# Raw retrieved rows into the output product, and joint phases computed in the encoder stage

## The diff under test

Tokenizer: the row sum stands ahead of the second rotary product, and GpSimd's split of the encoder weights goes in six pieces into the last steps. Encoders: VectorE computes the joint phases of a unit after the next unit's values. Phasors: sines of the joint columns come first, the running sum excludes a tile by a constant of negative ones, and TensorE sums the output weights' columns, which VectorE then centres. Retrieval: ScalarE copies o unnormalised to y; statistics are taken from y one step later; the reciprocal deviation is multiplied in when the product is added to h.

```diff
                         nc.vector.stream_shuffle(rope_s[:, m], ps_z[m], [lane ^ 1 for lane in range(32)]).then_inc(z_moved, 1)
+                    if live(s, SCORE):
+                        p = s - SCORE
+                        dve.wait_ge(exp_done, p + 1)
+                        nc.vector.tensor_reduce(ssum[:, :], probs[:, (i - SCORE) % 2], AX_X, ALU.add).then_inc(sum_done, 1)
+                    if live(s, 0):
+                        m = i % 2
                         dve.wait_ge(z_moved, s + 1)
                         nc.vector.scalar_tensor_tensor(out=windows(rope_s[:, m]), in0=windows(rope_s[:, m]), scalar=qkb[:, 1, j:j + 1], in1=sin,
                                                        op0=ALU.add, op1=ALU.mult).then_inc(rope_done, 1)
                     if live(s, SCORE):
-                        p, m = s - SCORE, i - SCORE
-                        dve.wait_ge(exp_done, p + 1)
-                        nc.vector.tensor_reduce(ssum[:, :], probs[:, m % 2], AX_X, ALU.add).then_inc(sum_done, 1)
+                        p = s - SCORE
...
                         nc.gpsimd.tensor_tensor(qk_t[:, turn(i), j], rope_c[:, m], rope_s[:, m], ALU.add).then_inc(rope_added, 1)
+                    elif isinstance(s, int) and s < LAST + 3 * KC:
+                        low_encoder(s - LAST)
+                def low_encoder(piece):
+                    i, k = (0, piece // 2) if piece < 2 * KC else (1, piece - 2 * KC)
+                    half = NHID * P // 2
+                    cols = slice(piece % 2 * half, (piece % 2 + 1) * half) if i == 0 else slice(0, DIM)
+                    pool.wait_ge(enc_high, i + 1)
+                    nc.gpsimd.tensor_tensor(enc_hl[i][:, LO, k, cols], enc_w[i][:, k, cols], high(enc_hl[i][:, HI, k, cols]), ALU.subtract)
...
                 steps(pool, step)
-                for i in range(len(enc_w)):
-                    pool.wait_ge(enc_high, i + 1)
-                    nc.gpsimd.tensor_tensor(enc_hl[i][:, LO], enc_w[i][:, :, :], high(enc_hl[i][:, HI]), ALU.subtract)
...
+                def joint_phases(u):
+                    m = tiles(u)
+                    q = th[:, bass.ds(u * EU * NCOL, m * NCOL)].rearrange("p (i n) -> p i n", n=NCOL)[:, :, 0:COL_L].rearrange("p i (q n) -> p i q n", q=2)
+                    sets = q[:, :, :, JOINT:JOINT + PLANES].rearrange("p i q (s j) -> p i q j s", s=SETS)
+                    dve.wait_ge(ph_copied, u + 1)
+                    nc.vector.tensor_reduce(jsum[:, 0:m], sets, AX_X, ALU.add).then_inc(joint_summed, 1)
+                    dve.wait_ge(joint_summed, u + 1)
+                    nc.vector.tensor_scalar(jturn[:, 0:m], jsum[:, 0:m], 0.5, MAGIC, ALU.mult, ALU.add).then_inc(joint_turned, 1)
+                    dve.wait_ge(joint_turned, u + 1)
+                    nc.vector.tensor_scalar(jturn[:, 0:m], jturn[:, 0:m], MAGIC, -2.0, ALU.subtract, ALU.mult).then_inc(joint_back, 1)
+                    dve.wait_ge(joint_back, u + 1)
+                    nc.vector.tensor_tensor(q[:, :, :, 0:JOINT], jturn[:, 0:m], jsum[:, 0:m], ALU.add)
...
+                    if not first(u):
+                        joint_phases(u - 1)
...
+                joint_phases(UNITS)
...
+            def _(pool):
+                nc.gpsimd.memset(g["kq"][:, :, :, :], 0.0)
...
+                def magnitude(out, x):
+                    return V.scalar_tensor_tensor(out=out, in0=x, scalar=-1.0, in1=x, op0=ALU.mult, op1=ALU.max)
+                for c in (COL_K, COL_Q):
+                    n = magnitude(cosine[:, :, c:c + JOINT], angle[:, :, c:c + JOINT])
+                n.then_inc(abs_done, 1)
...
+                for out, x in zip(others(cosine), others(angle)):
+                    magnitude(out, x).then_inc(abs_done, 1)
+                dve.wait_ge(columns_summed, 1)
+                for k in range(KC):
+                    V.scalar_tensor_tensor(out=g["wout"][:, k, :], in0=ps_wout[:, 0:DIM], scalar=-1.0 / DIM, in1=g["wout"][:, k, :], op0=ALU.mult, op1=ALU.add)
...
+                first = ps_tot[:, :].rearrange("p (b f t) -> p b f t", b=B, t=TPB)[:, :, :, 0]
+                done(V.tensor_tensor(first, first, g["jcls"][:, :].unsqueeze(1).to_broadcast([P, B, 2 * JOINT]), ALU.add))
...
-                done(V.tensor_tensor(tot[:, :], tot[:, :], ps_tot[:, :], ALU.subtract))
+                dve.wait_ge(sums_ready, 2)
                 done(V.tensor_tensor(km[:, :], tot[:, :], ps_pre[:, :], ALU.add))
                 k5 = km[:, :].rearrange("p (b c f t) -> p b c f t", b=B, c=2, f=JOINT)
-                for b in range(B):
-                    n = V.tensor_tensor(k5[:, b].rearrange("p c f t -> p (c f) t"), k5[:, b].rearrange("p c f t -> p (c f) t"),
-                                        g["jcls"][:, :].unsqueeze(2).to_broadcast([P, 2 * JOINT, TPB]), ALU.add)
...
-                act.wait_ge(joint_ready, 1)
-                nc.scalar.activation(trig[:, :, 1, :], t3[:, :, 0:NPH], ACT.Sin, scale=PI_IN)
+                nc.scalar.activation(joint(sine), joint(angle), ACT.Sin, scale=PI_IN)
                 act.wait_ge(abs_done, 1)
-                nc.scalar.activation(trig[:, :, 0, :], trig[:, :, 0, :], ACT.Sin, bias=g["half_pi"][:, :], scale=-PI).then_inc(trig_ready, 1)
+                nc.scalar.activation(joint(cosine), joint(cosine), ACT.Sin, bias=g["half_pi"][:, :], scale=-PI).then_inc(trig_ready, 1)
                 act.wait_ge(trig_ready, 1)
                 nc.scalar.activation(g["jcls"][:, :].rearrange("p (c f) -> p c f", c=2), trig[:, CLS, :, 0:JOINT], ACT.Copy).then_inc(trig_ready, 1)
+                for out, x in zip(others(sine), others(angle)):
+                    nc.scalar.activation(out, x, ACT.Sin, scale=PI_IN)
+                for i, x in enumerate(others(cosine)):
+                    act.wait_ge(abs_done, i + 2)
+                    nc.scalar.activation(x, x, ACT.Sin, bias=g["half_pi"][:, :], scale=-PI)
...
+                for k in range(KC):
+                    n = nc.tensor.matmul(ps_wout[:, 0:DIM], const[:, C_ONES:C_ONES + P], g["wout"][:, k, :], start=(k == 0), stop=(k == KC - 1))
+                n.then_inc(columns_summed, 1)
+                pe.wait_ge(trig_ready, 1)
+                for dst, col in ((ps_tot, C_ONES), (ps_pre, C_REST)):
+                    for b in range(B):
+                        for c in range(2):
+                            keys = trig[:, b * TPB:(b + 1) * TPB, c, COL_K:COL_K + JOINT].rearrange("p t f -> p f t")
+                            at = (b * 2 + c) * JOINT * TPB
                             n = nc.tensor.matmul(dst[:, at:at + JOINT * TPB], const[:, col:col + P], keys, start=True, stop=True)
-                n.then_inc(sums_ready, 1)
+                    n.then_inc(sums_ready, 1)
...
+                        act.wait_ge(o_ready, no + 1)
+                        after(act, yt_ready, two_before(no, t))
+                        after(act, raw_done, two_before(no, t))
+                        nc.scalar.activation(y[:, m, :], ps_o[m][:, 0:DIM], ACT.Copy).then_inc(y_ready, 1)
                         if b is not None:
                             act.wait_ge(state_ready, states(t, b) + 1)
                             nc.scalar.activation(st[0:LT, 1 - m, :], ps_state[0:LT, 0:DIM], ACT.Copy).then_inc(state_copied, 1)
+                    if live(s, 3, n):
+                        no, t = n0 + s - 3, s - 3
                         act.wait_ge(agg_done, no + 1)
                         after(act, rstd_done, two_before(no, t))
-                        nc.scalar.activation(ln_std[:, m:m + 1], ln_agg[:, m, 1:2], ACT.Sqrt, bias=g["eps"][:, :]).then_inc(std_done, 1)
-                    if live(s, 3, n):
-                        no, t = n0 + s - 3, s - 3
+                        nc.scalar.activation(ln_std[:, 1 - m:2 - m], ln_agg[:, 1 - m, 1:2], ACT.Sqrt, bias=g["eps"][:, :]).then_inc(std_done, 1)
                         act.wait_ge(yt_ready, no + 1)
                         after(act, w_ready, two_before(no, t))
                         nc.scalar.activation(y_t[:, 1 - m, :, :], ps_yt[:, 0:DIM].rearrange("p (k n) -> p k n", k=KC), ACT.Copy).then_inc(yt_copied, 1)
...
-                    def normalise():
-                        if live(s, 3, n):
-                            no = n0 + s - 3
-                            dve.wait_ge(rstd_done, no + 1)
-                            after(dve, yt_ready, two_before(no, s - 3))
-                            nc.vector.tensor_scalar(y[:, 1 - m, :], ps_o[1 - m][:, 0:DIM], ln_agg[:, 1 - m, 0:1], ln_rstd[:, 1 - m:2 - m],
-                                                    ALU.subtract, ALU.mult).then_inc(y_ready, 1)
-                    if live(s, 1, n):
-                        normalise()
-                    if live(s, 2, n):
-                        no, t = n0 + s - 2, s - 2
-                        dve.wait_ge(o_ready, no + 1)
-                        nc.vector.bn_stats(ln_raw[:, m, :], ps_o[m][:, 0:DIM]).then_inc(raw_done, 1)
-                        after(dve, y_ready, two_before(no, t))
```

(90 more changed lines are left out.)

## What the kernel has to compute

```python
joint_key = jnp.prod(kp, axis=2)                # product over 4 sets: phases add
joint_query = jnp.prod(qp, axis=2)
km = jnp.cumsum(joint_key, axis=1)
key_memory = jnp.concatenate([jnp.zeros_like(km[:, :1]), km[:, :-1]], axis=1)
resonance_mag = jnp.abs(key_memory * jnp.conj(joint_query)).mean(-1, keepdims=True)
...
write_gate = jax.nn.sigmoid(surprise_scale * (surprise - 0.5) + surprise_bias)
Vg = (V_real * write_gate).astype(jnp.complex64)
bound_all = key_phasor[..., None] * Vg[:, :, None, :]
mem_all = jnp.cumsum(bound_all, axis=1)
ret_all = mem_all * jnp.conj(query_phasor)[..., None]
...
mu = total.mean(-1, keepdims=True)
var = ((total - mu) ** 2).mean(-1, keepdims=True)
h = (total - mu) / jnp.sqrt(var + LN_EPS) * out_ln_g + out_ln_b
return h @ out_w + out_b
```

## The kernel as it stood

| what | us |
|---|---|
| median of the timed runs | 1164.72 |
| profiled execution, its own time | 1164.46 |
| its span in the trace | 1162.7 |
| PE busy | 1005.4 (86%) |
| DVE busy | 733.9 (63%) |
| ACT busy | 617.0 (53%) |
| POOL busy | 435.1 (37%) |

### One profiled run, no edit

How to read it: one execution, slowest core, us unless ns; L and a number is a source line. 1 busy time by engine, 2 the same in 40 slices (tenths; PEclk the granted TensorE clock), 3 DMA queues, 4 the chain that set the end, 5 groups by cost and what they waited for, 6 DMA issues and landing times. The chain is left out here.

```text
span 1162.7 us, 30182 instructions
## 1 busy us (share of the span) xinstructions
PE 1005.4 (86%) x10631; PEld 867.6 (75%) x10631; DVE 733.9 (63%) x1916; ACT 617.0 (53%) x1505; POOL 435.1 (37%) x765
## 2 busy tenths in 40 slices
PE   6899999999849999999998299999993119999996
PEld 5677777777639999999997167778772118999995
DVE  6999999999733332222222558888888755556442
ACT  5666666666534545545544434444545606666552
POOL 4777777777551111111110033333550022432321
PEclk9999999999889999999999579999996558999998
DMA  6111001000000000000000001113113510111100
GB/s 194 34 30 29 27 27 30 29 27 7 2 1 1 2 0 0 0 0 0 0 0 1 9 9 47 36 37 128 36 38 133 191 36 28 52 49 37 45 28 18
DMA packets 44071, 40.66 MB, mean 35 GB/s; under 512 B 4932, under 2 KB 41320, under 8 KB 44008
## 3 DMA queue, kind: packets, MB, share of 16 engines
q1 hardware_dynamic: 40936, 31.44, 8.4%
q0 software_dynamic: 3072, 8.39, 2.3%
HBM read 18.84 MB, written 20.98 MB: 34 GB/s over the span
## 5 line engine op out<-in xcount | busy, mean ns | idle before, releaser
L628 DVE TENSOR_TENSOR xn_t<-bank,xn_t 128x512 fp32r<-128x512 f32 (+1 forms) x33 | 22.6, 684 | 197.5 <-ACT xn_t L673 197.5
L687 ACT ACTIVATE hid<-bank,enc_b 128x256 f32<-128x256 f32 (+1 forms) x231 | 109.2, 473 | 58.8 <-PE bank L80 58.8
L78 PE MATMUL bank<-xn_t,enc_w 128*128 128x256 f32 (+1 forms) x462 | 133.0, 288 | 1.5 <-DVE xn_t L628 1.5
L664 POOL TENSOR_TENSOR h<-h,bias_wide 128x512 f32 (+2 forms) x33 | 42.1, 1276 | 235.9 <-DVE xn L621 235.9
L80 PE MATMUL bank<-xn_t,enc_w 128*128 128x256 f32 (+1 forms) x462 | 129.2, 280 | 0.0
L79 PE MATMUL bank<-xn_t,enc_w 128*128 128x256 f32 (+1 forms) x462 | 129.2, 280 | 0.0
L403 POOL TENSOR_TENSOR V<-V 128x512 f32<-128x512 f32 x64 | 82.6, 1291 | 70.9 <-DVE V L318 70.9
L78 PEld LDWEIGHTS bank<-xn_t,enc_w 128*128 128x128 f32 x462 | 87.7, 190 | 7.4 <-issue 5.5
L429 ACT ACTIVATE V<-V 128x512 f32<-128x512 f32 x64 | 40.4, 631 | 89.8 <-DVE V L307 89.8
L80 PEld LDWEIGHTS bank<-xn_t,enc_w 128*128 128x128 f32 x462 | 87.8, 190 | 0.0
L79 PEld LDWEIGHTS bank<-xn_t,enc_w 128*128 128x128 f32 x462 | 87.7, 190 | 0.0
(11 more groups left out here) (330 smaller groups left out, 3143.8 us busy)
## 6 DMA issues: line engine op xcount, KB each, us to landing
V<-in_x_t SPq DMA_DIRECT2D x64, 128.0 KB, 2.2
rows<-h SPq DMA_DIRECT2D x16, 512.0 KB
out<-h SPq DMA_DIRECT2D x16, 512.0 KB
ffn_raw<-in_ffn_w SPq DMA_DIRECT2D x2, 1024.0 KB, 7.3
th<-in_enc_w SPq DMA_DIRECT2D x1, 896.0 KB, 6.2
V<-in_qkv_w SPq DMA_DIRECT2D x3, 256.0 KB, 3.7
f_h<-rows,idx POOLq DMA_INDIRECT x32, 2.8
out<-f_res,idx POOLq DMA_INDIRECT x32, 2.4
```

Source lines behind the costliest of these rows:

```text
L78: nc.tensor.matmul(out, lhs[HI], rhs[HI], start=start, stop=False)
L664: nc.gpsimd.tensor_tensor(rest, rest, wide[:, W_OUT, :].unsqueeze(1).to_broadcast([P, w, DIM]), ALU.add)
L687: nc.scalar.activation(hid[:, c, 0:n], ring[c % RING][:, 0:n], ACT.Gelu, bias=b1[:, c:c + 1]).then_inc(gelu_done, 1)
```

## Forecast, written ahead of the run

The prediction took VectorE to bind tokenizer and retrieval, and TensorE's waiting for joint phases and sines to count in the phasor stage; savings of 8, 4.5, 10 and 14 us, summed as 36, gave 1129 us, range 1116 to 1143.

## Timing with the edit

Run time went down by 4.0%.

The changed kernel takes 1118.74 us (median of 4 runs, 1117.69 to 1122.35) against 1165.56; the ratio is 0.9601, its 95% interval 0.9573 to 0.9628. The profiled execution took 1117.69 us, its span is 1115.1.

A forecast was written before the change was run, and what follows sets the result against it.

The forecast's parts named there:

- Tokenizer: Tokenizer stage: an operation put between row sum and reciprocal saves 0.12 us in each of 64 steps, 8 us.
- GpSimd's weight split: End of the tokenizer: VectorE's 4.69 us wait nearly all goes once the split uses GpSimd's idle time, 4.5 us.
- Phasor stage: Phasor stage: TensorE's 12.56 us of waiting shrinks with joint sums moved to the encoders and joint sines first, 10 us.
- Retrieval loop: Retrieval: normalised copy and mask's wait leave VectorE, TensorE then binds at 2.82 us instead of 3.08; 14 us over 56 steps.
- The slower kernel that the forecast feared: ScalarE's extra copy makes TensorE wait 0.6 us in 64 steps: 38 us added, 22 saved, 1180 us; chance of slower 0.04.

## Looking back

### Why the time was inside the range, and which steps were wrong

The main cause of the measured 47 us (1165.56 to 1118.74) is the order of operations on VectorE, which set the pace of two pipelines. Operations that stood directly behind one whose result, or whose wait, held them were moved away from it; VectorE's steps became shorter, and TensorE got its inputs in time. Of the 47.6 us that the spans differ the tokenizer gained 14.4 and the retrieval 21.3; the phasor stage gave 11.0 more and GpSimd's weight split 4.4, and the encoders took 3.8 longer. With the tokenizer's row sum alone put back next to its reciprocal that stage ended 14.8 us later (whole kernel 1129.56 us). With the old retrieval alone put back the kernel took 1139.70 us, 21 more than the changed one's 1118.74, and moving one wait in that old retrieval took 10 us off again. So order on VectorE is shown for about 25 of the 47 us; what made the other 11 of the retrieval is open.

The forecast, 1129 us with a range of 1116 to 1143, held the time, with a sum of 36 us whose terms missed in three places: the tokenizer, the ends of the retrieval and the encoders. Luck had a part in it: without the 3.8 us that the encoders took longer, for which the forecast had no term, the time would by estimate (1118.74 less 3.8) have been about 1115, just below the range.

- **Tokenizer, put at 8 us because TensorE was thought to have little room: mis-sized, it gave 14.4.** A step of this pipeline, one tile's turn, fell from 4.72 to 4.42 us, 0.30 in place of the forecast 0.12. The forecast named one dependent pair, the row sum and its reciprocal; the same move also parts the shuffle from the rotary product that needs it, and each parting brings the next operation forward by 0.14 us (from 0.77 to 0.63 and from 0.72 to 0.58 us in the mean of some 50 steps). TensorE's matmul row before was nearly without gaps (232.28 of 240 us) and was taken for a limit, but matmul ends are modelled. The row of the weight loads showed more room: it was busy for 181.72 of these 240 us, and ahead of the transposes' loads it stood idle for 25.9 us in about 50 steps before (0.5 us a step), and 7.7 in 49 after. The first fence is before, 60 to 300 us, the second after, 60 to 280 us (count | busy, mean ns | idle before):

```profile
L236 PEld LDWEIGHTS bank<-const,V 128*128 128x128 f32 x202 | 21.3, 141 | 25.9 <-issue 25.8
```

```profile
L236 PEld LDWEIGHTS bank<-const,V 128*128 128x128 f32 x196 | 24.3, 141 | 7.7 <-issue 2.7
```

The Trainium skill says in Perfetto Trace Analysis, Identifying the Most-Contended Engine, that matmul occupancy is not a good measure of how close a kernel is to roofline, because pipelined matmuls look smaller in the trace. The two traces agree that the row is a poor measure, though here it looked fuller than the work was: 232.28 of 240 us at 4.72 us a step, and 217.67 of 220 at 4.42.

- **GpSimd's weight split moved into the last steps, put at 4.5 us: right.** VectorE's wait at the end of the tokenizer fell from 4.69 to 0.31 us.

- **Phasor stage, put at 10 us by small sines first and the joint sums moved away: right, 11.0 measured.** The stage fell from 27.0 to 16.0 us. With all sines put ahead of the joint cosines again it took 21.6 us, so that the order of the sines makes 5.6 of the 11 and the rest came with the other edits of the stage, the moved sums among them.

- **Retrieval loop, put at 14 us because a normalised copy of 0.53 us and a wait of 0.2 leave VectorE and TensorE's 2.82 us then bind: right in size and in the main line, but moving the copy to ScalarE wasn't needed.** From the mask (VectorE's product of scores and a constant) of the eighth tile on, the loop gained 15.3 us, and TensorE then ran 100 us of 100. The wait counts: in the old stage one wait moved from ahead of the mask to behind it, and nothing else, gave 10 us (1139.70 to 1129.75). The engine of the copy doesn't: with a plain copy on VectorE the kernel took 1117.86 us, the same as with it on ScalarE. The forecast's own numbers allow for that, as 3.08 less 0.53 and 0.2, plus 0.41 for the plain copy, is 2.76 us, still under TensorE's 2.82. What kept most steps at 2.94 us or more once the wait was moved isn't separated: 0.10 us of waiting was left behind the mask, and VectorE still made the normalised copy, 0.12 us longer than the plain one. So for that half of the gain neither order nor load is shown.

- **Ends of the retrieval: left out of the sum, 6 us.** From the last mask to the router fell from 12.0 to 9.4 us; the last two transposes had waited 1.10 and 1.42 us for a normalised row before, and don't wait after. The first seven steps fell by 3.4 us. About 2 of these belong to TensorE's clock in the one profiled execution and not to the change: behind the phasor stage, in which TensorE ran for 4.84 of 16 us, the second step took 3.13 us at a granted clock of 1.00 (2.4 GHz). In three other profiles with the same retrieval code it took 5.18 and 5.17 us at 0.50 (1.2 GHz), as before the change (5.34), and 3.16 at 1.00.

- **Encoders, for which the sum had no term: 3.8 us longer in the profile.** Every second unit took 8.71 us in place of 8.50. The joint phases aren't shown to be the cause: without them it was 8.50, but of the six kernels that have them two had 8.50 as well and four 8.71, with the same code in this stage.

The slower kernel that the forecast feared, with TensorE waiting for ScalarE behind its extra copy, didn't come: ScalarE was busy for 52.81 us of 100 in the loop, and TensorE had no idle time.

### What to carry to other kernels

Before moving work off a busy engine, look for pairs of neighbouring instructions in which the second needs the first, and for waits put ahead of an operation that doesn't need them: here one moved wait was worth 10 us, one moved reduction 14.8 us of its stage, and the choice of engine for a plain copy nothing. Work out the step again with the moved operation left where it was, to see whether the move is needed. For TensorE's room look at its weight loads too, not at the matmul row alone. At the end and start of a pipelined stage count its chain once as well.

### What was not expected of the hardware

- On VectorE an operation that waited for the one just ahead started after that one's end, and one that didn't started before it. In the tokenizer before, the reciprocal started in the mean 0.72 us after a sum of 0.68; after, where the next operation doesn't need the sum, it starts 0.58 us after a sum of 0.67. In the retrieval before, the mask, which had only to wait for the statistics of 0.42 us ahead of it, started 0.68 us after them; with the wait moved behind it, 0.34. The Trainium skill says in VectorE: DVE Perf Modes, The DRAIN you can't avoid, that in a chain of eight copies a semaphore after each "costs nothing extra here", and that an operation which isn't held starts earlier. The second agrees with these rows. Taken as a rule for this kernel, the first would let the order of the row sum change nothing, and the measured 14.8 us decides.

- The encoder's units have two paces that no edit tried here accounts for. In the profile of the changed kernel neighbouring activations of both units of a pair are 0.71 us apart; in that of the kernel with all sines first, whose code is the same up to there, those of every second unit are 0.68 apart. Two lines of such a unit each, the changed kernel first:

```profile
412.54 0.48 ACT L716 ACTIVATE hid<-bank,enc_b 128x256 f32<-128x256 f32 x1 [0.23 <-PE bank L80]
413.25 0.48 ACT L716 ACTIVATE hid<-bank,enc_b 128x256 f32<-128x256 f32 x1 [0.23 <-PE bank L80]
```

```profile
414.73 0.48 ACT L716 ACTIVATE hid<-bank,enc_b 128x256 f32<-128x256 f32 x1 [0.20 <-PE bank L80]
415.41 0.48 ACT L716 ACTIVATE hid<-bank,enc_b 128x256 f32<-128x256 f32 x1 [0.20 <-PE bank L80]
```

The granted clock is 1.00 in both stretches. The slower pace makes some 3 us in the kernel's span; its cause stays open.
